# The cross attention's set-up products taken out of the stretch before the first scores and run as seven pieces among the first two head groups

## What was changed

The stretch of products ahead of the first scores is gone. Seven pieces (two for the keys, two for the values, two for the query product, one for the bias row) stand at every tenth step of the first two head groups of sequence 0 (a group has 48 steps), in the ring of three banks; VectorE takes each. The operands, which lay where the probabilities of the first group go, now lie in the half of the value tile that sequence 1 uses and in the tiles of the border's rows. The column of ones of that half is therefore set by GpSimd after the last piece, and sequence 1 waits for it.

```diff
--- before.py
+++ after.py
@@ -119,6 +119,9 @@
             ("v", b, 2 * h + 1)]
 
 
+SETUP = [("kx", 0, 0), ("kx", 0, 1), ("va", 0, 0), ("va", 0, 1), ("mx", 0, 0), ("mx", 0, 1), ("br", 0, 0), ("ones", 0, 0)]
+
+
 def spread(at, pieces, start, stop):
     for n, piece in enumerate(pieces):
         at[start + n * (stop - start) // len(pieces)].append(piece)
@@ -126,6 +129,8 @@
 
 EXTRAS = [[[] for _ in range(NG * N_S2)] for _ in range(B)]
 for b_ in range(B):
+    if b_ == 0:
+        spread(EXTRAS[b_], SETUP, 6, 2 * N_S2 - 10)
     if b_ > 0:
         spread(EXTRAS[b_], border_half(b_ - 1, 0) + border_half(b_ - 1, 1), 0, 112)
         for hf_ in range(2):
@@ -139,7 +144,8 @@
 
 
 TAKEN_BY = {"o1": "dve", "o2": "dve", "o3": "dve", "c1": "act", "c2": "dve", "c3": "act", "c4": "dve", "r1": "act", "r2": "dve",
-            "r3": "dve", "x": "dve", "qr": "dve", "ckv": "dve", "q": "dve", "kr": "dve", "k": "dve", "v": "act"}
+            "r3": "dve", "x": "dve", "qr": "dve", "ckv": "dve", "q": "dve", "kr": "dve", "k": "dve", "v": "act",
+            "kx": "dve", "va": "dve", "mx": "dve", "br": "dve"}
 IN_PARTS = ("o2", "x", "ckv", "q", "k")
 ENTRIES = BEFORE + [q for e in EXTRAS for at_ in e for q in at_] + AFTER
 PIECES = [q for q in ENTRIES if q[0] in TAKEN_BY]
@@ -271,6 +277,7 @@
         kbs = at("kbs", [P, HG, T], F32R, kbs_at)
         pT_at = region(16384)
         pT = at("pT", [P, 2, HG, HALF], F32, pT_at)
+        vaug_at = top[0]
         vaug = at("vaug", [P, 2, NT, NH, HD + 1], F32)
         oT_at = region(O_SLOTS * T * 4)
         oT = at("oT", [P, O_SLOTS, T], F32, oT_at)
@@ -278,14 +285,15 @@
 
         w_in = at("w_in", [P, W_COLS], F32, oT_at)
         stg_k = at("stg_k", [P, 2, 2, HALF], F32R, oT_at + 8192)
-        cxT = at("cxT", [P, 2, B * NS], F32, pT_at)
-        kw_s = at("kw_s", [P, 2, D], F32, pT_at + 2560)
-        qw_s = at("qw_s", [P, 2, D], F32, pT_at + 4608)
-        vw_s = at("vw_s", [P, 2, D], F32, pT_at + 6656)
-        kxT = at("kxT", [P, 2, B * NS], F32, pT_at + 8704)
-        bias_s = at("bias_s", [P, 4], F32, pT_at + 11264)
-        qb_b = at("qb_b", [P, 2, P], F32, pT_at + 11328)
-        vb_b = at("vb_b", [P, D], F32, pT_at + 12352)
+        setup_at = vaug_at + NT * NH * (HD + 1) * 4
+        cxT = at("cxT", [P, 2, B * NS], F32, setup_at)
+        kxT = at("kxT", [P, 2, B * NS], F32, setup_at + 2560)
+        bias_s = at("bias_s", [P, 4], F32, setup_at + 5120)
+        kw_s = at("kw_s", [P, 2, D], F32, x2_at)
+        qw_s = at("qw_s", [P, 2, D], F32, x2_at + 2048)
+        vw_s = at("vw_s", [P, 2, D], F32, x2_at + 4096)
+        qb_b = at("qb_b", [P, 2, P], F32, x2_at + 6144)
+        vb_b = at("vb_b", [P, D], F32, x2_at + 7168)
 
         ps = ctx.enter_context(nc.psum_tensor("ps", [P, 8, 512], F32))
 
@@ -300,8 +308,7 @@
         s_w, s_cx, s_c = sem("w_loaded"), sem("ctx_loaded"), sem("consts_loaded")
         s_id, s_rope0 = sem("identity_loaded"), sem("first_rope_tables_loaded")
         s_wh, s_wl, s_init = sem("w_high_done"), sem("w_low_done"), sem("init_done")
-        s_qbb, s_xk, s_xk_read = sem("qb_spread"), sem("xk_ready"), sem("xk_read")
-        s_xm, s_xm_read = sem("xm_ready"), sem("xm_read")
+        s_qbb, s_ones = sem("qb_spread"), sem("second_ones_placed")
         s_pc = sem("piece_ready")
         s_pc_by = {"act": sem("piece_taken_by_scalar"), "dve": sem("piece_taken_by_vector")}
         s_hi = sem("piece_high")
@@ -425,7 +432,7 @@
         def half_of(piece):
 
             kind, _, n = piece
-            if kind in ("o1",):
+            if kind == "o1":
                 return n // HT
             if kind in ("o2", "o3", "c1", "c4", "r1", "st1", "ag1", "no1", "st2", "ag2", "no2"):
                 return n // 2
@@ -451,7 +458,7 @@
                 pool.dma_start(xs[E * CAP:ROWS], filling[E * P:]).then_inc(s_sc, 16)
                 pool.memset(wr[:, :, :], 0.0).then_inc(s_init, 1)
                 pool.memset(m_all[:, :, :, :], 0.0).then_inc(s_init, 1)
-                pool.memset(vaug[:, :, :, :, HD:HD + 1], 1.0).then_inc(s_init, 1)
+                pool.memset(vaug[:, 0, :, :, HD:HD + 1], 1.0).then_inc(s_init, 1)
                 pool.memset(one[:, :], 1.0).then_inc(s_init, 1)
                 pool.memset(taken[:, :], 0.0).then_inc(s_init, 1)
                 pool.memset(nhalf[:, :], -0.5).then_inc(s_init, 1)
@@ -484,6 +491,9 @@
                         if h == 0 or b + 1 < B:
                             pool.wait_ge(s_pc, READY[q])
                             load_x(*((b, 1) if h == 0 else (b + 1, 0)))
+                    elif kind == "ones":
+                        pool.wait_ge(s_pc_by["dve"], TAKEN[("br", 0, 0)])
+                        pool.memset(vaug[:, 1, :, :, HD:HD + 1], 1.0).then_inc(s_ones, 1)
                     elif kind in ("qr", "kr"):
                         pool.wait_ge(s_pc_by["dve"], TAKEN[q])
                         pool.tensor_tensor(rt[:, 0, :], rt[:, 0, :], rt[:, 1, :], ALU.add).then_inc(s_ra, 1)
@@ -785,6 +795,8 @@
                     b, g, u = STEPS[s]
                     j, c = S2_STEPS[u]
                     q0, q1 = max(j * P, c * HALF), (c + 1) * HALF
+                    if (b, g, u) == (1, 0, 0):
+                        pe.wait_ge(s_ones, 1)
                     if j == 0 and s > 0:
                         pe.wait_ge(s_oT, group_no(b, g) * 2 + c)
                     if DIAG[u]:
@@ -868,6 +880,23 @@
                         pe.wait_ge(act_took, TAKEN[("c3", b, n // 2)])
                         for i in range(2):
                             ins = pe.matmul(o[:, i * D:(i + 1) * D], pxT[:, n % 2 * 2 + i, :], vall[:, b, :], start=True, stop=True)
+                    elif kind == "kx":
+                        pe.wait_ge(s_cx, 112)
+                        for m in range(2):
+                            ins = pe.matmul(o[:, 0:B * NS], kw_s[:, m, n * P:(n + 1) * P], cxT[:, m, :], start=m == 0, stop=m == 1)
+                    elif kind == "va":
+                        for i in range(2):
+                            for m in range(2):
+                                ins = pe.matmul(o[0:NS, i * D:(i + 1) * D], cxT[:, m, (2 * n + i) * NS:(2 * n + i + 1) * NS],
+                                                vw_s[:, m, :], start=m == 0, stop=m == 1)
+                    elif kind == "mx":
+                        pe.wait_ge(dve_took, TAKEN[("kx", 0, 1)])
+                        for m in range(2):
+                            ins = pe.matmul(o[:, 0:B * NS], qw_s[:, m, n * P:(n + 1) * P], kxT[:, m, :], start=m == 0, stop=m == 1)
+                    elif kind == "br":
+                        pe.wait_ge(s_qbb, 2)
+                        for m in range(2):
+                            ins = pe.matmul(o[:, 0:B * NS], qb_b[:, m, :], kxT[:, m, :], start=m == 0, stop=m == 1)
                     elif kind == "r1":
                         pe.wait_ge(s_ln, NORMED[("no2", b, n)])
                         ins = turn(o, x2, n % 2)
@@ -885,29 +914,6 @@
                     piece(q)
                 pe.wait_ge(s_pc_by["dve"], TAKEN[("k", 0, (1, 1))])
                 pe.wait_ge(s_pc_by["act"], TAKEN[("v", 0, 3)])
-                pe.wait_ge(s_cx, 112)
-                for c in range(2):
-                    for m in range(2):
-                        ins = pe.matmul(ps[:, c, 0:B * NS], kw_s[:, m, c * P:(c + 1) * P], cxT[:, m, :],
-                                        start=m == 0, stop=m == 1)
-                    ins.then_inc(s_xk, 1)
-                for b in range(B):
-                    for m in range(2):
-                        ins = pe.matmul(ps[0:NS, 2 + b, 0:D], cxT[:, m, b * NS:(b + 1) * NS], vw_s[:, m, :],
-                                        start=m == 0, stop=m == 1)
-                    ins.then_inc(s_xk, 1)
-                pe.wait_ge(s_xk_read, 2)
-                for c in range(2):
-                    for q in range(2):
-                        ins = pe.matmul(ps[:, c, 0:B * NS], qw_s[:, q, c * P:(c + 1) * P], kxT[:, q, :],
-                                        start=q == 0, stop=q == 1)
-                    ins.then_inc(s_xm, 1)
-                pe.wait_ge(s_qbb, 2)
-                pe.wait_ge(s_xm_read, 1)
-                for q in range(2):
-                    ins = pe.matmul(ps[:, 2, 0:B * NS], qb_b[:, q, :], kxT[:, q, :], start=q == 0, stop=q == 1)
-                ins.then_inc(s_xm, 1)
-                pe.wait_ge(s_xm_read, B + 3)
                 for n in range(N_S1):
                     s1_unit(0, 0, n)
 
@@ -1018,6 +1024,8 @@
                             act.wait_ge(s_rk, m * 16)
                         act.activation(rs[:, 0, :], rt[:, 0, :], ACT.Copy).then_inc(s_rh, 1)
                     elif kind == "v":
+                        if b == 1 and n == 0:
+                            act.wait_ge(s_ones, 1)
                         copied(vaug[:, b % 2, 2 * n:2 * n + 2, :, 0:HD], o.rearrange("p (t h d) -> p t h d", t=2, h=NH))
                     elif kind == "o2":
```

(25 more changed lines are left out.)

## The computation

```python
def attention(x, W_kv_down, W_k_up, W_v_up, W_q, W_q_rope, W_k_rope, W_o):   # 16 heads of 16, plus a shared rope part of 32
    c_kv = x @ W_kv_down
    k_rope = rotary(c_kv @ W_k_rope)
    k, v = heads(c_kv @ W_k_up), heads(c_kv @ W_v_up)
    q, q_rope = heads(x @ W_q), rotary(x @ W_q_rope)
    scores = (einsum('bqhd,bkhd->bhqk', q, k) + einsum('bqr,bkr->bqk', q_rope, k_rope)[:, None]) / sqrt(48)
    w = softmax(where(causal, scores, -inf), axis=-1)
    return einsum('bhqk,bkhd->bqhd', w, v).reshape(B, T, 256) @ W_o

def cross(query, ctx, mask, q_w, q_b, k_w, k_b, v_w, v_b):                      # ctx: 77 rows a sequence
    q = query @ q_w.T + q_b
    k = ctx @ k_w.T + k_b
    v = ctx @ v_w.T + v_b
    scores = where(mask, -1e9, einsum('nqd,nkd->nqk', q, k) / sqrt(256))
    return softmax(scores, axis=2) @ v

def experts(x, Wr, w1, w3, w2):                                               # 8 experts, the best 2 of each row
    ...

x = layernorm(x + attention(x, ...))             # x: 4 x 1024 x 256, float32
x = layernorm(x + cross(x, ctx_1024, mask, ...)) # ctx_1024: 4 x 77 x 256
x = layernorm(x + experts(x, ...))
```

## The kernel as it stood

| | |
|---|---|
| median of 3 runs | 1478.66 us (1475.04 to 2470.1) |
| the profiled execution | 1475.69 us, its span 1473.7 us |
| mean granted TensorE clock | 0.939 |
| TensorE (PE) busy | 1270.7 us, 86% |
| VectorE (DVE) busy | 822.1 us, 56% |
| ScalarE (ACT) busy | 624.9 us, 42% |
| GpSimd (POOL) busy | 385.7 us, 26% |
| chain that ended last | PE 70%, DVE 15%, DMA 7%, issue 3%, ACT 3% |

### One profiled run, no edit

One profiled execution on the slowest core, in us unless ns is written; L12 is line 12 of the kernel. 1 busy time (PEld: TensorE's weight loads), 2 busy tenths in 40 slices (PEclk: granted clock), 3 DMA queues, 4 the chain that ended last, 5 costly groups with the idle time before them and its releaser, 6 DMA issues.

```text
span 1473.7 us, 23282 instructions
## 1 busy us (share of the span) xinstructions
PE 1270.7 (86%) x7084; PEld 911.3 (62%) x7085; DVE 822.1 (56%) x2744; ACT 624.9 (42%) x1307; POOL 385.7 (26%) x532
## 2 busy tenths in 40 slices
PE   5789998999889989899889989864599999999970
PEld 3455565566565566666566655543488888888860
DVE  5575664587774667777467765358333333333326
ACT  2125554544554545445545445443233333333324
POOL 6401133011344011326211323131222222222225
PEclk9769999999999999999999999985799999999995
DMA  6933327612245543125571231343211111111129
GB/s 223 206 64 44 58 91 176 120 37 33 51 111 162 102 87 59 45 57 145 118 130 38 38 57 46 128 159 125 80 50 50 50 50 50 50 50 50 50 68 306
DMA packets 84371, 133.29 MB, mean 90 GB/s; under 512 B 15360, under 2 KB 47104, under 8 KB 84128
## 3 DMA queue, kind: packets, MB, share of 16 engines
q1 hardware_dynamic: 65104, 83.87, 26.7%
q0 software_dynamic: 13440, 42.95, 8.5%
q10 hardware_dynamic: 5744, 5.43, 1.2%
HBM read 90.99 MB, written 43.07 MB: 91 GB/s over the span
## 4 chain that ended last, share of the span: by engine, by line
PE 70%; DVE 15%; DMA 7%; issue 3%; ACT 3%; POOL 2%; SPq 1%; ACTq 0%; DVEq 0%; POOLq 0%
PE ps L964 14%; PE ps L780 9%; PE ps L952 8%; PE ps L751 8%; PE ps L795 8%; PE ps L781 7%; PE ps L725 6%; DVE nm L1149 3%; PE ps L861 2%; PE ps L972 2%; DVE own_block L1154 2%; DMA kas<-scr_k 2%; DMA scr_q<-stg 2%; DVE nm L1147 2%; DMA qs<-nmaxT 2%
## 5 line engine op out<-in xcount | busy, mean ns | idle before, releaser
L1053 ACT ACTIVATE pT<-ps 128x512 f32<-128x512 f32 (+3 forms) x768 | 357.4, 490 | 395.3 <-PE ps L781 388.3
L780 PE MATMUL ps<-qs,kas 128*128 128x512 f32 (+2 forms) x768 | 300.8, 397 | 26.1 <-DVE stg L1190 8.7
L1149 DVE TENSOR_REDUCE nm<-ps 128x1 f32<-128x512 f32 (+3 forms) x256 | 227.1, 887 | 96.8 <-PE ps L751 96.4
L781 PE MATMUL ps<-qs,kbs 128*128 128x512 f32 (+2 forms) x768 | 265.4, 351 | 0.0
L780 PEld LDWEIGHTS ps<-qs,kas 128*128 128x128 f32 x768 | 146.3, 190 | 175.5 <-ACT pT L1053 67.4
L751 PE MATMUL ps<-kas,qs 128*128 128x512 f32 (+2 forms) x768 | 216.7, 371 | 15.5 <-DVE nm L1154 8.3
L529 POOL TENSOR_SCALAR_AFFINE_SELECT pT<-pT 128x512 f32<-128x512 f32 x128 | 81.6, 638 | 450.2 <-ACT pT L1053 449.9
L751 PEld LDWEIGHTS ps<-kas,qs 128*128 128x128 f32 x768 | 137.7, 198 | 61.9 <-DVE nm L1154 33.2
L795 PE MATMUL ps<-pT,vaug 128*17 128x512 f32 (+3 forms) x1536 | 162.6, 496 | 0.5 <-POOL pT L529 0.5
L1154 DVE CUSTOM_DVE_ANT_0 own_block<-ps,tri_q 128x128 f32<-128x128 f32 x512 | 133.8, 282 | 48.3 <-PE ps L751 48.3
L781 PEld LDWEIGHTS ps<-qs,kbs 128*128 128x128 f32 x768 | 147.4, 192 | 7.6
(11 more groups left out here) (200 smaller groups left out, 1783.6 us busy)
## 6 DMA issues: line engine op xcount, KB each, us to landing
xb<-xs SPq DMA_DIRECT2D x72, 129.0 KB, 2.1
scr_q<-stg POOLq DMA_DIRECT2D x16, 512.0 KB, 5.1
qs<-scr_r SPq DMA_DIRECT2D x32, 256.0 KB, 5.6
kas<-scr_r SPq DMA_DIRECT2D x32, 256.0 KB, 6.9
qs<-scr_q SPq DMA_DIRECT2D x64, 128.0 KB, 5.6
kas<-scr_k SPq DMA_DIRECT2D x64, 128.0 KB, 6.4
kbs<-scr_k SPq DMA_DIRECT2D x64, 128.0 KB, 3.6
w13l<-w SPq DMA_DIRECT2D x16, 512.0 KB, 8.0
```

Of the source, the lines that this page charges most:

```text
L780: pe.matmul(o, kas[:, g % 2, h, j * P:(j + 1) * P], qs[:, g % 2, h, w0:q1], start=True, stop=False)
L781: pe.matmul(o, kbs[:, h, j * P:(j + 1) * P], qs[:, g % 2, h, w0:q1], start=False, stop=True).then_inc(s_s2, 1)
L1053: act.activation(pT[:, s % 2, h, 0:q1 - q0], ps[:, BANK[("s2", b, g * N_S2 + k)], q0 - w0:q1 - w0], ACT.Exp, scale=ATT_SCALE).then_inc(s_e ...
L1149: dve.tensor_reduce(nm[:, 0, k:k + 1], both[:, 0:i * P], AX.X, ALU.max)
```

## Timing with the edit

The kernel now needs 0.55% more time.

| | before | after |
|---|---|---|
| median | 1475.59 us (19 runs) | 1482.96 us (19 runs) |
| ratio, with its 95% interval | | 1.0055 (1.0039 to 1.0070) |
| span of the profiled execution | 1473.7 us | 1475.9 us |
| mean granted TensorE clock | 0.939 | 0.939 |
| first scores for probabilities | 91.34 us | 88.10 us |

The change made the kernel 7.4 us slower by the medians. The ratio is taken over the fast runs alone, which leaves out one execution of before of 2470.1 us, and is not the quotient of the medians (1.0050); its interval stands for 5.8 to 10.3 us. The profiled execution (1477.9 us) is the fastest of the changed kernel's 19, so its 2.2 us over the span of before is too small a picture. Where the time goes is still to be read from it.

A forecast was written before the change was run, and what follows sets the result against it. Until 91.3 us a preamble in which TensorE waits was taken to bound the kernel, afterwards TensorE itself. An earlier start, added products and ring stalls, -4 + 9 + 0.5, on a base near 1477 gave 1482 us, range 1474 to 1489 us.

The forecast's parts named there:

- The lump gives little back: Ahead of the first scores: of 12.4 us removed, the scores start only some 4 us earlier.
- Why the row waits: First group's row of maxima, ready at about 83 us, lands near 87.5, behind the second group's loads in the same queue.
- The price of the products: In the head groups, where TensorE has no holes, the same products add 8.6 to 9.5 us.
- The handing over: Seven more uses of the three-bank ring, taken by VectorE in the midst of maxima, may add 0 to 2 us of stalls.
- The sum: Whole kernel: -4 + 9 + 0.5, about 5 us longer on a base near 1477 us, so 1482 us, 0.3% longer.
- What the earlier start is worth: At the first scores: a start some 4 us earlier, counted as -4 in the forecast of the whole time.

## Review

### Why the prediction was right in its time, and where its steps were off

The main cause of the measured outcome, 7.4 us more (ratio 1.0055, 1.0039 to 1.0070): the cross attention's products went from a stretch in which TensorE otherwise waits for loads to head groups in which TensorE is full, and there their own time is added: between the first scores and the third group's row of maxima TensorE was busy for 84.0 us instead of 75.1. With the products left out, and the operands in their new places, the kernel was at 0.9997 (0.9976 to 1.0018) of the time before. With the same products kept but run in the gap between the eighth and the ninth score unit of the first group it took 1477.36 us, where the changed kernel took 1484.23 us on the same chip.

- **The lump gives little back.** The prediction said that of the 12.4 us between the lump's start and the first scores after it only some 4 us would show, because of two waits behind it. Both are there: the second half of the keys landed at 63.47 us (forecast 62.5), and the row of maxima, issued at 83.95 us (forecast 83), let the scores start at 88.10 us (forecast 87.5). The start moved by 3.24 us in the first trace of the changed kernel and 2.45 us in the second.
- **Why the row waits.** The prediction put it down to standing in the same queue as the second group's loads. That step is wrong. With the row issued by ScalarE's queue instead, it took 5.63 us to land, against 4.10 and 5.56 us in two traces by SyncE's, and the time was 1.0056 of that before. In all these traces the DMA engines are full until 86 to 87 us and the row lands about 1 us after they have run empty; issued to idle DMA engines it took 2.24 us before, and 2.23 us with the lump put back ahead of the scores. So what holds it back are the loads in the DMA engines; in which way is open. The Trainium skill, "DMA: Bandwidth & Descriptors", section "Issuing engines are not separate DMA queues", says that DMAs started by different engines run on the same 16 DMA engines and interleave there, whoever starts them. The 5.63 us agree with the sharing; no gain from the interleaving shows.
- **The price of the products.** Forecast were 8.6 to 9.5 us. By their own records they are busy for 9.9 us, and the stretch from the first scores to the third group's row grew by 7.9 and 7.3 us in the two traces (77.26 to 85.14 and 84.60 us). TensorE as a whole was busy for 8.9 us more there in the first trace, within the forecast. The step was a little high because it let none of this fall into holes: TensorE's waits for the maxima at the ends of groups sum to 1.0 us in the changed kernel's first two groups, against 2.0 us before.
- **The handing over.** The prediction allowed 0 to 2 us for stalls of the three-bank ring. With the products cut to 16 columns, but every piece, bank and VectorE operation kept, the stretch was 2.1 us longer than without the pieces (79.41 against 77.28 us), which is just what those small products were busy. No stall is visible beyond it.
- **The sum.** Forecast was -4 + 9 + 0.5, about 5 us more, on a base of 1477 us, so 1482 us. As far as the fourth group's row the sum holds: the changed kernel starts 3.2 us early and the stretch takes 7.9 us more in one trace, 2.5 and 7.3 us in the other, and at that row it is 5.0 us behind in both (238.20 against 233.20 us). Measured at the end were 7.4 us more by the medians, 5.8 to 10.3 us by the ratio's interval. What lies between is not in the sum, and its cause stays open. In part the 1482.96 us came out so close by luck: the base was 1.4 us too high (1475.59 us were measured) and the addition 2.4 us too low.
- **What the earlier start is worth.** The sum takes the whole lead to the end, and this is not settled. With the products left out the kernel was 2.3 us ahead at the start and at the third group's row, 1.1 us ahead at the fourth (232.07 against 233.20 us), and 0.4 us ahead in time by the ratio, whose interval runs from 3.5 us ahead to 2.7 us behind. With the old stretch of products put back beside the pieces, and so without the lead, the ratio was 1.0057, that of the changed kernel. Both point to a lead of little worth, but the intervals leave some 3 us open.
- **Why the profile alone misleads.** The profiled pair differs by 2.2 us. The second trace of the changed kernel has a span of 1481.2 us, and the 5.3 us between the two traces of one kernel arise after 238 us, in stretches where the granted clock was 1.00 in one and 0.96 to 0.98 in the other. The trace of the kernel before has three such stretches too, worth 4.9 us by an estimate from their rows, and these hide most of the changed kernel's loss in the pair.

### What to carry to other kernels

Before work is moved off a serial stretch, ask what the stretch waits for once the work is gone: here a load and then full DMA engines left 3 us of 12.4, and the work had been filling time in which TensorE had nothing else to do. Work moved into a stretch where an engine is busy throughout costs its own time there, however well it is cut into pieces; the place for it is the wait, and the same products put into it cost 0.18% instead of 0.67% against the kernel before on one chip. A lead or a loss read early in a trace is to be followed from mark to mark, and in more than one execution, since later stretches can differ by as much between two executions of one kernel.

### What the runs showed of the hardware that was not expected

- A 16 KB transfer issued while the loads kept the DMA engines full landed no sooner from an empty queue of another engine: 5.63 us against 4.10 and 5.56 us by the queue of the loads, and 2.24 us when the DMA engines were idle.
- In the changed kernel the clock stood at 0.50 (1.2 GHz) from 49.5 to 92 us, though TensorE was busy for 9.01 of the 10 us from 70 to 80. With the same products in the gap it was 1.00 (2.4 GHz) from 60 to 66 us, after TensorE had been busy for all of the 4 us from 56 to 60; in the kernel before it was 1.00 from 56 to 61 us, after TensorE had been busy for all of the 4 us from 52 to 56.
- The granted clock is below full in different stretches in different executions of one kernel. By an estimate from the rows this was worth 6.3 us in four stretches, almost as much as the change itself.
